# Adding x to the FFN's down product on TensorE instead of VectorE

## The edit

For pairs 0 to 5 of the first FFN and 0 to 4 of the second, TensorE starts the sum in `DN` with a product of twice the identity and the pair's 256 columns of x, and the down product is accumulated on it. ScalarE writes half the sum to `x_tok`, at the start of its next step, ahead of the copy to `xh_T`. VectorE's `leave` runs only for the pairs that are left. A matrix with twice the identity is made once, at the start, by ScalarE.

```diff
+        def summed(f, s):
+            return s < (PAIRS - 2, LAST - 2)[f]
...
                 pe.wait_ge(q_T_ready, round_of(f, s) + 1)
                 wait(pe, ffn_added, pair_of(f, s))
                 if f > 0 and s == 0:
 
                     pe.wait_ge(attn_added, 4)
+                if summed(f, s):
+                    pe.wait_ge(ident2_ready, 1)
+                    nc.tensor.matmul(psum[:, DN, 0:PD], ident2[:, :], x_tok[:, 2 * s:2 * s + 2, :].rearrange("p t d -> p (t d)"),
+                                     start=True, stop=False, skip_group_check=True)
                 for t in range(2):
                     for c, (at, n) in enumerate(CH):
                         mm = nc.tensor.matmul(psum[:, DN, t * D:(t + 1) * D], xh_T[0:n, s % 2, t, c, :], down_T[0:n, c, :],
-                                              start=(c == 0), stop=(c == NCH - 1))
+                                              start=(c == 0 and not summed(f, s)), stop=(c == NCH - 1),
+                                              skip_group_check=summed(f, s))
                 mm.then_inc(down_ready, 1)
...
+            def leave(f, s):
+                act.wait_ge(down_ready, pair_of(f, s) + 1)
+                nc.scalar.activation(x_tok[:, 2 * s:2 * s + 2, :], down_ps, ACT.Copy, scale=0.5).then_inc(ffn_added, 1)
+
             def ffn_step(f, s):
 
+                if s > 0:
+                    leave(f, s - 1)
                 copy(f, s)
...
+            act.wait_ge(ident_ready, 1)
+            nc.scalar.activation(ident2[:, :], ident[:, :], ACT.Copy, scale=2.0).then_inc(ident2_ready, 1)
...
             norm_a(3)
+            leave(0, PAIRS - 3)
             copy(0, PAIRS - 2)
...
                 ffn_step(1, s)
+            leave(1, LAST - 3)
             copy(1, LAST - 2)
...
-                if d >= 3:
+                if d >= 3 and not summed(f, d - 3):
                     leave(f, d - 3)
```

More of the change, by code:

```diff
@@ L77, in macaron @@
         ident = sb("ident", [P, P])
+        ident2 = sb("ident2", [P, P])
         minus_half = sb("minus_half", [P, TILES])
@@ L159, in macaron @@
         ident_ready = sem("ident_ready")
+        ident2_ready = sem("ident2_ready")
         gamma_ready = sem("gamma_ready")
```

## The program it belongs to

```python
x = x + 0.5 * ffn(layernorm(x), w_gate, w_up, w_down)
x = x + attn(layernorm(x), gamma, wq, wk, wv, wa, wg, wo)   # projections, a complex scan over the rows, wo
x = x + 0.5 * ffn(layernorm(x), w_gate, w_up, w_down)

def ffn(x, w_gate, w_up, w_down):          # inner width 352
    h = silu(fp4_linear(x, w_gate)) * fp4_linear(x, w_up)
    return fp4_linear(h, w_down)

def fp4_linear(x, w):                      # both sides quantized in blocks of 16 along the last dimension
    return fp4_quant_dequant(x) @ fp4_quant_dequant(w).T
```

## Baseline

| | |
|---|---|
| time, median of 2 runs | 202.88 us (202.74 to 203.01) |
| profiled execution: time, span | 204.72 us, 202.8 us |
| mean granted TensorE clock | 0.874 |
| busy: TensorE / its weight loads | 129.1 us (64%) / 93.4 us (46%) |
| busy: VectorE | 165.6 us (82%) |
| busy: ScalarE | 111.7 us (55%) |
| busy: GpSimd | 109.1 us (54%) |
| chain that ended last | TensorE 38%, VectorE 26%, ScalarE 19%, issue 8%, GpSimd 6% |

### Its profile

How to read it: one execution, slowest core, us unless ns; L and a number is a source line. 1 busy time by engine, 2 the same in 40 slices (tenths; PEclk the granted TensorE clock), 3 DMA queues, 4 the chain that set the end, 5 groups by cost and what they waited for, 6 DMA issues and landing times.

```text
span 202.8 us, 2337 instructions
## 1 busy us (share of the span) xinstructions
PE 129.1 (64%) x645; PEld 93.4 (46%) x645; DVE 165.6 (82%) x365; ACT 111.7 (55%) x216; POOL 109.1 (54%) x144
## 2 busy tenths in 40 slices
PE   0387544989987959999000004630697888989765
PEld 0384221666665858888000000420474447666554
DVE  2999899799989952555889899999557999998961
ACT  2326746354457493859899994141354474544540
POOL 2488257656786886554100047476224787755570
PEclk9999999699999999999955555585589699999999
DMA  5900000000000000000000000000000000000111
GB/s 169 235 0 0 2 0 0 3 0 2 0 2 3 2 0 0 0 3 0 0 0 2 0 0 0 0 0 2 0 0 0 0 3 0 26 26 26 31 52 52
DMA packets 6236, 3.24 MB, mean 16 GB/s; under 512 B 528, under 2 KB 6224, under 8 KB 6224
## 3 DMA queue, kind: packets, MB, share of 16 engines
q1 hardware_dynamic: 5552, 2.67, 4.8%
q10 hardware_dynamic: 672, 0.43, 0.7%
HBM read 2.05 MB, written 1.05 MB: 15 GB/s over the span
## 4 chain that ended last, share of the span: by engine, by line
PE 38%; DVE 26%; ACT 19%; issue 8%; POOL 6%; DMA 2%; SPq 0%; DVEq 0%; POOLq 0%; ACTq 0%
PE psum L379 9%; PE psum L368 7%; PE psum L414 6%; PE psum L359 5%; ACT xh_T L578 5%; PE psum L343 4%; DVE q_round L974 3%; DVE recip L1211 2%; DVE q_round L977 2%; DVE q_amax L971 2%; DVE q_in L1019 2%; DMA w_raw<-in_L_ffn_w_up_dram 2%; POOL q_fp L825 2%; DVE stats L965 2%; ACT q_in L548 2%
## 5 line engine op out<-in xcount | busy, mean ns | idle before, releaser
L817 POOL TENSOR_TENSOR q_val<-q_in,q_inv 128x960 f32<-128x960 f32 (+3 forms) x20 | 29.3, 1465 | 25.6 <-DVE q_inv L992 25.6
L825 POOL TENSOR_TENSOR q_fp<-q_round,q_nscale 128x960 f32<-128x960 f32 (+3 forms) x20 | 29.3, 1464 | 11.5 <-DVE q_round L977 11.5
L584 ACT ACTIVATE silu<-psum 128x352 f32<-128x352 f32 x32 | 14.9, 466 | 25.9 <-PE psum L359 25.9
L379 PE MATMUL psum<-down_T,xh_T 128*128 128x128 f32 x180 | 23.9, 282 | 6.6 <-ACT xh_T L578 5.9
L379 PEld LDWEIGHTS psum<-down_T,xh_T 128*128 128x128 f32 x180 | 21.2, 191 | 13.4 <-ACT xh_T L578 12.7
L421 PE MATMUL psum<-x_tok,ident 128*128 128x512 f32 x8 | 6.8, 944 | 27.0 <-DVE recip L1211 27.0
L971 DVE TENSOR_REDUCE q_amax<-q_in 128x60 f32<-128x960 f32 (+3 forms) x21 | 19.1, 911 | 4.3 <-ACT q_in L548 3.8
L414 PE MATMUL psum<-a_T,proj_w 128*128 128x256 f32 x96 | 22.3, 382 | 0.0
L578 ACT COPY xh_T<-psum 128x1024 f32<-128x1024 f32 (+1 forms) x15 | 13.7, 911 | 15.0 <-PE psum L343 15.0
L974 DVE SCALAR_TENSOR_TENSOR q_round<-psum,q_val 128x960 f32<-128x960 int32 (+4 forms) x22 | 19.1, 867 | 1.7 <-ACT psum L566 1.6
L977 DVE SCALAR_TENSOR_TENSOR q_round<-psum,q_round 128x960 f32<-128x960 int32 (+4 forms) x22 | 19.5, 885 | 0.8
(11 more groups left out here) (123 smaller groups left out, 313.3 us busy)
## 6 DMA issues: line engine op xcount, KB each, us to landing
x_tok<-in_L_attn_x_dram SPq DMA_DIRECT2D x4, 256.0 KB, 4.8
out_dram<-x_tok SPq DMA_DIRECT2D x7, 128.0 KB, 1.8
w_raw<-in_L_ffn_w_down_dram ACTq DMA_DIRECT2D x1, 176.0 KB, 4.3
w_raw<-in_L_ffn_w_gate_dram ACTq DMA_DIRECT2D x1, 128.0 KB, 3.3
w_raw<-in_L_ffn_w_up_dram SPq DMA_DIRECT2D x1, 128.0 KB, 3.4
proj_raw<-in_L_attn_wa_dram SPq DMA_DIRECT2D x1, 128.0 KB, 3.3
proj_raw<-in_L_attn_wq_dram SPq DMA_DIRECT2D x1, 64.0 KB, 4.1
proj_raw<-in_L_attn_wk_dram SPq DMA_DIRECT2D x1, 64.0 KB, 3.9
```

Of the source, the lines that this page charges most:

```text
L379: mm = nc.tensor.matmul(psum[:, DN, t * D:(t + 1) * D], xh_T[0:n, s % 2, t, c, :], down_T[0:n, c, :], start=(c == 0), stop=(c == NCH - 1))
L817: nc.gpsimd.tensor_tensor(blocks(q_val[:, slot, lo:hi]), blocks(q_in[:, slot, lo:hi]), spread(q_inv[:, slot, lo // BLOCK:hi // BLOCK], n), ...
L825: nc.gpsimd.tensor_tensor(blocks(q_fp4[:, slot, lo:hi]), blocks(q_round[:, slot, lo:hi]), spread(q_nscale[:, q % 3, lo // BLOCK:hi // BLOC ...
```

## Forecast, written ahead of the run

The prediction took a ring through TensorE and ScalarE to bound both FFN loops; +1.7 us in the second FFN, +1.4 us in the first, and -0.36 and +0.35 us behind the first loop made +3.1 us, 206.0 us, range 204.6 to 207.2 us.

## On the chip

Slower: a run takes 2.0% more time than it did.

| | before | after |
|---|---|---|
| time, median | 203.71 us (10 runs, 202.74 to 206.08) | 207.41 us (11 runs, 206.63 to 209.86) |
| ratio, 95% interval | | 1.0195 (1.015 to 1.024) |
| profiled execution: time, span | 204.72, 202.8 us | 208.75, 206.9 us |
| mean granted TensorE clock | 0.874 | 0.859 |
| busy TensorE / VectorE / ScalarE / GpSimd | 129.1 / 165.6 / 111.7 / 109.1 us | 135.2 / 162.8 / 116.7 / 109.1 us |

The kernel is slower by 1.95%, which is 4.0 us of 203.7, clear of noise, and whether it is over 2% is open. The median of before is now 203.71 us; the 202.88 us shown ahead was that of its first two runs. A few executions of either kernel fall into a slower state; they count in the medians, and the ratio and its interval leave them out.

The account below looks back on a forecast made before the run.

Parts of the forecast that it names:

- What bounds the loops: Both FFN loops: a ring through TensorE and ScalarE bounds them, with nothing else on the chain in a 5.36 us step.
- The size of the product: In the ring, behind the wait for the copy: one float32 product of 256 columns costs 0.43 us.
- The two loops: Down products of pairs 0 to 3 on the chain: +1.7 us in the second FFN, +1.4 us in the first.
- ScalarE's copy fits in its idle time: Ahead of the copy to xh_T: ScalarE's new copy, some 0.35 us, fits into 0.73 us of idle time.
- Behind the first loop: Chain over VectorE loses one addition (-0.36 us), gains ScalarE's last new copy (+0.35 us); last pairs' products run beside slack.
- The sum: Whole kernel: all terms together add +3.1 us.
- The predicted time: Whole kernel: 206.0 us, range 204.6 to 207.2 us, with 82% for within 2%.
- The strongest way to the other side: First FFN: six steps follow VectorE's 0.36 us and shorten (-2.2 us), against +1.7 us in the second, giving 202.4 us.

## Review

### Why the prediction was right in its cause and missed in its number

The kernel became slower because the new product stands in the ring that paces both FFN loops (down product, gate half, up product and transposes on TensorE, ScalarE's copy to xh_T, and the next down product), behind TensorE's wait for that copy, and lengthens each step by its full 0.44 us: the step of the second FFN went from 5.36 to 5.79 us. With the product issued ahead of that wait and nothing else altered, the step was 5.36 us again and the time 203.75 us against 204.45 us of the kernel before (ratio 0.9978, 0.9936 to 1.0021). With the product alone, as a product of zeros, in the kernel before, the step was 5.79 us and the ratio 1.0181 (1.0089 to 1.0272, four runs), beside 1.0195 (1.015 to 1.024) for the whole change.

The Trainium skill, "TensorE: Matmul & The Clock Gate", section "Step-by-step: what each phase is for", states that the MATMULs stay in program order and only weight loads are pulled ahead of them. By that rule a product whose operands are long there doesn't step over the wait ahead of it, and the trace agrees: TensorE idled 0.51 us in each step right ahead of the new product, whose x and identity were ready, and used that idle time only when the program named the product first.

Point by point:

- **What bounds the loops**, the ring through TensorE and ScalarE without slack: right. The chain after the change has the same links and one more.
- **The size of the product**, forecast as 0.43 us from six such products that took 2.59 us: right, 0.44 us measured.
- **The two loops**, forecast as four products each, +1.7 us in the second FFN and +1.4 us in the first, where up products that VectorE held back would wait no longer (-0.3 us): right in size, 1.74 and 1.44 us. But the 0.3 us did not need the addition's removal from VectorE. With the product of zeros alone, where VectorE still adds x, the steps of the first FFN were 5.79 us as well and the up product took 1.18 us: the longer step alone gives VectorE its slack.
- **ScalarE's copy fits in its idle time**: right. It takes 0.38 us and ScalarE still idles 0.43 us. With the copy and without the product the ratio was 0.9982 (0.9944 to 1.0021).
- **Behind the first loop**, forecast as one VectorE addition less (-0.36 us) and one ScalarE copy more (+0.35 us) on the chain, with the last pairs' products beside slack: this step failed. In the two kernels with no product behind the wait the chain does run so, with 0.27 us of ScalarE's copy in place of the addition. In the changed kernel it leaves VectorE and runs over the products of pairs 4 and 5, and the stretch took 0.20 us more. In the second FFN the last product, of pair 4, is on the chain too but costs 0.01 us, as the path over VectorE and GpSimd that it replaced was as long. Behind it the end gained 0.21 us, nearly all in the down product ahead of the last one, which takes 1.34 us where VectorE no longer adds x and 1.57 us before. That gain was not forecast, and that the two cancel is luck.
- **The sum**, +3.1 us: the loops and tails of the two traces give 1.44 + 0.20 + 1.74 - 0.21 = 3.17 us. Measured were 3.7 us between the medians and 4.0 us by the ratio, whose interval (+3.1 to +4.9 us of 203.71) just reaches the forecast. Against the median of 25 further runs of the kernel before, 204.45 us, it is 2.96 us. The forecast took TensorE's clock outside the loops for unchanged. In the two profiled executions it was not: 0.60 us came from a longer stretch at the lower clock ahead of the first loop and 0.31 us from a later rise behind the attention. The first differs so between executions that it can't be put down to the change: in the six traces of this case the first down stage starts anywhere from 38.77 to 41.04 us, latest in the kernel with ScalarE's copy alone and earliest with the product alone. Whether a part of the 0.6 us over it is its own is open, as the two medians of the unchanged kernel, 203.71 and 204.45 us, lie 0.74 us apart.
- **The predicted time**, 206.0 us and no more than 207.2, against 207.41 us: the step that failed is the base. The +3.1 us were put on 202.88 us, the median of two runs 0.3 us apart, and the range left 1.2 us above the sum. Ten runs of the same kernel had the median 203.71 us and went up to 206.08 us, and 25 further ones had 204.45 us. Of the 1.41 us missed, 0.83 us is the base by the ten runs, and the other 0.6 us is the open part above. On 203.71 us the same sum gives 206.8 us, on 204.45 us 207.6 us, on either side of what was measured.
- **The strongest way to the other side**, that the first FFN's steps follow VectorE's 0.36 us: it did not happen. With VectorE's addition gone and no product, the three steps of that loop took 16.19 us against 16.36 us before. VectorE was almost full, but it held the ring back by 0.28 us in all (steps of 5.47 and 5.53 us beside 5.36), and its relief took 0.17 us of that away, not 0.36 us a step.

### What to carry to other kernels

TensorE's idle time here was only of use to work that stood ahead of the wait in its program order. Before work is moved to an engine with idle time, look at which wait makes the idle time and on which side of it the new instruction comes; here one moved line made 0.44 us a step of difference. And relief for an engine that was 98% busy (VectorE, 5.43 of 5.53 us) was worth no more than its waits on the chain had shown, 0.17 of 0.28 us in three steps, and couldn't pay for 0.44 us a step put into the ring. Last, a forecast of a time needs a base as well as a sum: two runs that agreed within 0.3 us missed the median of ten by 0.83 us.

### What the runs showed of the hardware

The granted TensorE clock ahead of the first loop drops to its lower level (1.2 of 2.4 GHz) in all six executions traced, after a stretch in which TensorE was busy only in parts (1.38 of the 4 us ahead of the drop in the kernel before), but at another moment from one to the next: it was low from about 36 to 39 us in the kernel before, from about 29 to 39 us in the kernel after, and in the kernel with the product ahead of the wait it was back at the full level by 34 us, as these windows of it show:

```profile
28.00:34.00 6.00, 5.05 (x14) 2.61 (x13) 5.90 (x16) 2.96 (x8) 3.50 (x6) 0.80 0.00 0
34.00:40.00 6.00, 4.54 (x27) 3.49 (x28) 5.90 (x9) 3.23 (x6) 4.45 (x3) 1.00 0.01 3
```

The price shows in single products: the four instructions of the up product took 1.45 us at the full clock (at 29.85 us, before) and 2.71 us at the lower (at 29.77 us, after). 25 runs of the unchanged kernel lay between 202.64 and 207.37 us; how much of that spread comes from such stretches is not shown, but it makes two runs a poor base.

For adding x to 128 x 256 float32 numbers, the rows give 0.36 us on VectorE, and 0.44 us on TensorE with 0.38 us on ScalarE in its place.
